# Sums of two duos made on H in PSUM, and an inverse root from one scan

## The chip, the cores and the metric

One Trainium2 chip, all 8 cores. Each core works on 8 of the 64 graphs and shares nothing with the others. The metric is the device time of the slowest core, in microseconds (us).

## What is computed

For each of 64 graphs x is 128 x 128 (nodes by features) and adj holds a relation 0 to 4 for each pair of nodes. First a graph layer, then a chain of 30 small steps:

```python
xn = layernorm(x)                                   # eps 1e-5, no weights
h  = einsum('rbnm,bmd->rbnd', adj == r (r = 1..4), xn)
x1 = x + einsum('rbnd,rdo->bno', h, weight) + bias
h  = layernorm(x1)
for _ in range(30):
    h = h + 0.01 * tanh(h)
    h = h * sigmoid(h)                              # silu
    h = layernorm(h) * ln_w + ln_b
    h = einsum('bsc,dc->bsd', h, W) + b
out = x1 + h
```

## The kernel before

The 8 graphs of a core are 4 duos of 2 (j = 0 to 3), and duos 0, 1 and duos 2, 3 are the two waves that share a root computation. Engines are TensorE (PE), VectorE (DVE), ScalarE (ACT), GpSimd (POOL) and SyncE (SP, which issues the DMAs). Every engine runs its own list in order and waits on semaphores; the order is written out by hand.

**Ahead of the steps.** Normalisation of x (`root_steps(0, w, ...)`), relation masks, `gather` and `weigh` on TensorE make x1 in PSUM, `add_gnn(j)` (L499) adds x and the bias, `x1_stats(j)` takes the statistics (L400). The layer norm's weights are folded into one matrix w_eff and one row b_row, by way of w_cent, two transposes (L640, L641), `b_raw` (L531) and `b_row` (L535). `first_h(j)` (L509) writes the first H of a duo. On VectorE the order is: add_gnn(0), add_gnn(1) with their statistics, root of wave 0, w_cent, first_h(0), first_h(1), b_raw, add_gnn(2), statistics, b_row, add_gnn(3), statistics, root of wave 1, first_h(2), first_h(3). On TensorE it is: ..., weigh(4), weigh(5), the two transposes, weigh(6), weigh(7) (8 matmul records each, L609), then a wait for w_eff and b_raw, then the steps with 10 warming matmuls in front of the first T. GpSimd makes x1b = x1 + b_raw for the end (L307) as soon as b_raw is there.

**A step** (H is 100 times h, so that H + tanh is the sum wanted):

- ScalarE: T = tanh(H) for duos 0 to 3 (L365); G = silu(sum) for duos 0 to 3 (L370); the copy of the transposed G out of PSUM for duos 0 to 3 (L374); V = result x root for graphs 3 and 5 (L382)
- TensorE: for duos 0 and 3 the sum H + T as two matmuls with the identity into PSUM (L653 for H, L657 for T); the transposes of G (L662); the products with w_eff (L668), which go to PSUM banks 4 to 7 (graphs 3 and 5: banks 1 and 2)
- VectorE: the sum U = H + T of duos 1 and 2 (L545); the statistics of G (L400); the roots of both waves, four small operations each (L419, L427, L430, L434), interleaved; the new H = result x root + b_row of graphs 1, 0, 2, 4, 7, 6 (L561)
- GpSimd: the new H = V + b_row of graphs 3 and 5 (L314)

A fp32 matmul of 128 columns (or 256) appears in the profile as two records; a transpose as one. H, T, U, G, V lie in SBUF. The sum of duos 0 and 3 lies in `u_ps[j]`, which is the region `gt_ps[j]`, the first 256 columns of bank j; the transposed G is written there too.

The inverse root of a wave is made for 4 graphs at a time: L419 adds eps to the variances, L427 makes a first guess y by integer arithmetic on the bits, the scan L430 makes d = v y y - 1, and the scan L434 evaluates a polynomial of degree 4 in d and multiplies by y. A scan runs over 4 blocks of 9 elements.

Of the kernel before, what the change touches and what calls it, by code (L numbers as in the profile page):

```python
# [65 lines left out]
BLOCK = 9  # L66
SCAN = WAVE * BLOCK
V_AT, Y_AT, D_AT, ONES_AT, Y_TERM_AT, ROOT_AT = 0, 1, 2, 3, 6, 6
ROOT_OPS = 4
# [26 lines left out]
SUM_BY_PE = (0, 3)  # L96
# [5 lines left out]
def build(nc, x, adj_t, gw, gb, ln_w, ln_b, fw, fb, out):  # L102
    ctx = ExitStack()
    with ctx:
# [27 lines left out]
        zeros = sb("zeros", [P, P])  # L132

# [13 lines left out]
        H = sb("H", [P, DUOS, DUO, P])  # L147
# [9 lines left out]
        factors_terms = sb("factors_terms", [P, WAVES, 2 * SCAN + BLOCK + 3])  # L157
        d_block = sb("d_block", [P, WAVES, SCAN])
# [23 lines left out]
        u_ps = gt_ps  # L182
# [9 lines left out]
        warm_ps = ps[:, 3, 0:P]  # L192
# [32 lines left out]
        root_op = sems("root_op", WAVES)  # L225
        h_ready = sems("h_ready", DUOS)
# [43 lines left out]
        @block.gpsimd  # L270
        def _(pool):
            nc.gpsimd.memset(ident[:], 0.0).then_inc(zeroed, 1)
            nc.gpsimd.memset(factors_terms[:], 0.0).then_inc(zeroed, 1)
            nc.gpsimd.memset(coefs[:], 0.0).then_inc(zeroed, 1)
            pool.wait_ge(zeroed, 3)
            nc.gpsimd.affine_select(out=ident[:], in_=ident[:], compare_op=ALU.not_equal, fill=1.0, base=0,
                                    pattern=[[-1, P]], channel_multiplier=1).then_inc(ident_ready, 1)

            for w in range(WAVES):
                nc.gpsimd.memset(blocks(factors_terms[:, w, 0:SCAN])[:, :, ONES_AT:Y_TERM_AT], 1.0)  # L280
                nc.gpsimd.memset(blocks(factors_terms[:, w, SCAN:2 * SCAN])[:, :, D_AT], -1.0)
            for i, factor in enumerate(ROOT_FACTORS):
                for k, c in enumerate(QUARTIC):
                    last = nc.gpsimd.memset(blocks(coefs[:, i])[:, :, Y_AT + k], c * factor * math.sqrt(P))
            last.then_inc(scan_ready, 1)

            pool.wait_ge(adj_loaded[1], 16)
            nc.gpsimd.tensor_copy(adj_b[:, PER_WAVE:], adj_in[:, PER_WAVE:]).then_inc(adj_cast[1], 1)

            def with_bias(j):  # L290
                nc.gpsimd.tensor_tensor(xg[:, j], x_in[:, j], gb_row[:].unsqueeze(1).to_broadcast([P, DUO, P]),
                                        ALU.add).then_inc(xg_ready[j], 1)

            pool.wait_ge(weights_loaded, 16 * N_WEIGHT_DMAS)
            for loaded in x_loaded:
                pool.wait_ge(loaded, 16)
            for j in range(PER_WAVE):
                with_bias(j)
            nc.gpsimd.tensor_tensor(fw_w[:], fw_sb[:], lnw_row[:], ALU.mult).then_inc(fw_scaled, 1)
            nc.gpsimd.tensor_tensor(fw_b[:], fw_sb[:], lnb_row[:], ALU.mult).then_inc(fw_scaled, 1)  # L300
            for j in range(PER_WAVE, DUOS):
                with_bias(j)

            pool.wait_ge(b_raw_ready, 1)
            for j in range(DUOS):
                pool.wait_ge(x1_ready[j], 1)
                nc.gpsimd.tensor_tensor(x1b[:, j], x1[:, j], b_raw[:].unsqueeze(1).to_broadcast([P, DUO, P]),  # L307
                                        ALU.add).then_inc(x1b_ready[j], 1)

            def add_bias(i, g):  # L310
                j, e = divmod(g, DUO)
                final = i == STEPS - 1
                pool.wait_ge(scaled[g], i + 1)
                nc.gpsimd.tensor_tensor((o_sb if final else H)[:, j, e], V[:, j, e],  # L314
                                        x1b[:, j, e] if final else b_row[:], ALU.add).then_inc(biased[g], 1)

            pool.wait_ge(b_row_ready, 1)
            for i in range(STEPS):
                for g in BY_ACT:
                    add_bias(i, g)  # L320
# [3 lines left out]
        def _(act):  # L324
# [35 lines left out]
            def tanh(i, j):  # L360
                act.wait_ge(h_ready[j], i + 1)
                for g in BY_ACT:
                    if g // DUO == j and i > 0:
                        act.wait_ge(biased[g], i)
                nc.scalar.activation(T[:, j], H[:, j], ACT.Tanh, scale=1.0 / HSCALE).then_inc(tanh_ready[j], 1)  # L365

            def silu(i, j):
                act.wait_ge(sum_ready[j], i + 1)
                source = u_ps[j] if j in SUM_BY_PE else U[:, j]
                nc.scalar.activation(G[:, j], source, ACT.Silu, scale=1.0 / HSCALE).then_inc(silu_ready[j], 1)  # L370
# [22 lines left out]
        def _(dve):  # L393
            stt, tt, ts = nc.vector.scalar_tensor_tensor, nc.vector.tensor_tensor, nc.vector.tensor_scalar

            nc.vector.memset(zeros[:], 0.0).then_inc(zeros_ready, 1)

# [13 lines left out]
            def root_step(n, w, k):  # L411

                first, second = factors_terms[:, w, 0:SCAN], factors_terms[:, w, SCAN:2 * SCAN]
                v = blocks(second)[:, :, V_AT]
                if k == 0:
                    dve.wait_ge(stats_ready[w], (n + 1) * PER_WAVE)
                    if n == 0 and w == 0:
                        dve.wait_ge(scan_ready, 1)
                    ts(v, moment(w, 2), P * EPS, None, ALU.add).then_inc(root_op[w], 1)  # L419
                elif k == 1:  # L420
                    dve.wait_ge(root_op[w], root_ops(n - 1) + 1)

                    apart = SCAN + Y_TERM_AT - Y_AT
                    y = factors_terms[:, w, Y_AT:Y_AT + 2 * apart].rearrange("p (a b) -> p a b", a=2)
                    y = y[:, :, 0:SCAN].rearrange("p a (g k) -> p a g k", k=BLOCK)[:, :, :, 0:2]
                    v4 = v.unsqueeze(1).unsqueeze(3).to_broadcast([P, 2, WAVE, 2])
                    ts(y.bitcast(I32), v4.bitcast(I32), -0.5, MAGIC, ALU.mult, ALU.add).then_inc(root_op[w], 1)  # L427
                elif k == 2:
                    dve.wait_ge(root_op[w], root_ops(n - 1) + 2)
                    nc.vector.tensor_tensor_scan(d_block[:, w], first, second, 0.0, ALU.mult, ALU.add).then_inc(  # L430
                        root_op[w], 1)
                else:
                    dve.wait_ge(root_op[w], root_ops(n - 1) + 3)
                    nc.vector.tensor_tensor_scan(root[:, w], d_block[:, w], coefs[:, factor_of(n)], 0.0, ALU.mult,  # L434
                                                 ALU.add).then_inc(root_op[w], 1)
# [42 lines left out]
            root_steps(0, 0, 0, 3)  # L478
# [8 lines left out]
            for r in range(R):  # L487
                root_step(0, 1, r)
                masks(1, (r,))
# [15 lines left out]
            def first_h(j):  # L505
                wait_root(1, j // PER_WAVE)
                for e in range(DUO):
                    g = j * DUO + e
                    last = ts(H[:, j, e], x1[:, j, e], mean_of(g), root_of(g), ALU.subtract, ALU.mult)  # L509
                last.then_inc(h_ready[j], 1)  # L510
# [14 lines left out]
            root_step(1, 0, 3)  # L525
# [12 lines left out]
            root_steps(1, 1, 0, 3)  # L538
# [4 lines left out]
            def add_tanh(i, j):  # L543
                dve.wait_ge(tanh_ready[j], i + 1)
                tt(U[:, j], H[:, j], T[:, j], ALU.add).then_inc(sum_ready[j], 1)  # L545

# [4 lines left out]
            def result(i, g):  # L551
# [9 lines left out]
                done = stt(out=(o_sb if final else H)[:, j, e], in0=result_ps(g), scalar=root_of(g),  # L561
# [6 lines left out]
            for i in range(STEPS):  # L568
# [9 lines left out]
                for k in range(3):  # L578
# [3 lines left out]
                root_step(n, 1, 3)  # L582
# [5 lines left out]
        def _(pe):  # L588
# [52 lines left out]
            nc.tensor.transpose(bt_ps, b_sum[:].to_broadcast([P, P]), ident[:]).then_inc(w_turned, 1)  # L641
            weigh(6)
            weigh(7)

            pe.wait_ge(w_eff_ready, 1)
            pe.wait_ge(b_raw_ready, 1)

            def h_plus_tanh(i, j):

                pe.wait_ge(h_ready[j], i + 1)  # L650
                if i > 0:
                    pe.wait_ge(gt_ready[j], i)
                nc.tensor.matmul(u_ps[j], ident[:], H[:, j], start=True, stop=False)  # L653
                if i == 0 and j == 0:
                    warm_up(WARM_BEFORE_STEPS)
                pe.wait_ge(tanh_ready[j], i + 1)
                nc.tensor.matmul(u_ps[j], ident[:], T[:, j], start=False, stop=True).then_inc(sum_ready[j], 1)  # L657

            def turn(i, j):
                pe.wait_ge(silu_ready[j], i + 1)  # L660
                for e in range(DUO):
                    last = nc.tensor.transpose(gt_ps[j][:, e], G[:, j, e], ident[:])  # L662
                last.then_inc(turned[j], 1)

            def linear(i, j):
                pe.wait_ge(gt_ready[j], i + 1)
                for e in range(DUO):
                    last = nc.tensor.matmul(result_ps(j * DUO + e), g_t[:, j, e], w_eff[:], start=True, stop=True)  # L668
                last.then_inc(mm_ready[j], 1)

            for i in range(STEPS):
                for j in SUM_BY_PE:
                    h_plus_tanh(i, j)
# [35 lines left out]
```

## Time and profile before

| | us |
|---|---|
| median of 3 runs | 178.62 (177.56 to 178.91) |
| span of the profiled execution, slowest core (core 2) | 175.6 |
| spans of the 8 cores in it | 171.8 to 175.6 |
| TensorE matmul / VectorE / ScalarE / GpSimd busy, core 2 | 164.3 / 158.1 / 140.4 / 36.0 |

The span runs from the first to the last instruction of a core; the device time of a run is some 3 us longer than the profiled span. A matmul's duration in the profile is its time through the array, and the next one starts earlier than it ends, so a busy TensorE isn't TensorE at its peak. Instructions on VectorE and ScalarE overlap by about 0.1 us in the same way.

### The profile page before, as it was taken

Reading aid. Unit: us, or ns where it says so; the run is one execution under the profiler, and the core shown is the slowest. Engines: PE = TensorE matmul, PEld = TensorE weight load, DVE = VectorE, ACT = ScalarE, POOL = GpSimd, SP = SyncE. Lnnn points to the kernel's source line nnn. Section 1 sums busy time; section 2 is a strip of 40 time slices with the busy share of each in tenths; the row PEclk is TensorE's granted clock in tenths of the full one; section 3 lists DMA queues with packets and bytes.
Section 4 is the critical chain, followed back from the end, with each engine's and each line's share of the span. In section 5 each row is a group of like instructions: output and inputs, shape, how many; then the busy total and the mean of one; then the engine's idle time right before and its main releaser. Section 6 shows DMA issues by size and latency. Waiting matters only on the chain.

```text
span 175.6 us, 3800 instructions; the slowest of 8 cores (171.8 to 175.6 us)
## 1 busy us (share of the span) xinstructions
PE 164.3 (94%) x1084; PEld 133.9 (76%) x1084; DVE 158.1 (90%) x665; ACT 140.4 (80%) x441; POOL 36.0 (21%) x103
## 2 busy tenths in 40 slices
PE   7687889999999999999999999999999999999970
PEld 7464878878777787888877778888888777787860
DVE  1974999999999999999999999999999999999990
ACT  3593338888899888888889988888888999888860
POOL 4106531211122222222112222222211122222220
PEclk9999999999999999999999999999999999999996
DMA  4710000000000000000000000000000000000003
GB/s 122 204 37 10 6 0 2 0 6 0 2 0 4 0 0 4 0 4 0 0 0 6 0 2 0 4 2 0 0 0 4 2 2 0 4 0 0 2 3 120
DMA packets 1893, 2.41 MB, mean 14 GB/s; under 512 B 208, under 2 KB 1104, under 8 KB 1872
## 3 DMA queue, kind: packets, MB, share of 16 engines
q1 hardware_dynamic: 1872, 2.16, 4.2%
q8 instruction: 9, 0.15, 0.3%
q14 instruction: 12, 0.10, 0.2%
HBM read 1.64 MB, written 0.52 MB: 12 GB/s over the span
## 4 chain that ended last, share of the span: by engine, by line
PE 80%; DVE 6%; DMA 5%; SPq 2%; ACT 2%; issue 1%; POOL 0%; DVEq 0%
PE ps L668 31%; PE ps L657 18%; PE ps L653 15%; PE ps L662 15%; DMA fb_row<-in_L_ffn_b 5%; DVE st L400 2%; ACT T L365 1%; SPq L246 1%; PE ps L609 1%; DVE factors_terms L427 1%; SPq L257 1%; DVE H L509 1%; DVE o_sb L561 1%; DVE root L434 1%; DVE x L499 0%
## 5 line engine op out<-in xcount | busy, mean ns | idle before, releaser
L668 PE MATMUL ps<-w_eff,g_t 128*128 128x128 f32 x480 | 61.2, 281 | 0.0
L668 PEld LDWEIGHTS ps<-w_eff,g_t 128*128 128x128 f32 x480 | 55.8, 192 | 1.9
L314 POOL TENSOR_TENSOR H<-V,b_row 128x128 f32<-128x128 f32 x58 | 26.1, 455 | 116.3 <-ACT V L382 116.3
L561 DVE SCALAR_TENSOR_TENSOR H<-ps,root,b_row 128x128 f32<-128x128 f32 x174 | 49.6, 341 | 0.0
L400 DVE BATCH_NORM_STATS2 st<-G 128x6 f32<-128x256 f32 x120 | 45.1, 424 | 4.4 <-ACT G L370 2.3
L365 ACT ACTIVATE T<-H 128x256 f32<-128x256 f32 x120 | 43.2, 407 | 4.8 <-DVE H L509 3.9
L657 PE MATMUL ps<-T,ident 128*128 128x256 f32 x120 | 41.8, 430 | 0.1
L653 PE MATMUL ps<-H,ident 128*128 128x256 f32 x120 | 38.6, 403 | 0.5 <-DVE H L509 0.5
L374 ACT COPY g_t<-ps 128x256 f32<-128x256 f32 x120 | 35.9, 396 | 0.0
L382 ACT ACTIVATE V<-ps,root 128x128 f32<-128x128 f32 x60 | 22.0, 367 | 15.0 <-PE ps L668 12.6
L662 PE MATMUL ps<-ident,G 128*128 128x128 f32 x240 | 32.3, 278 | 0.0
L662 PEld LDWEIGHTS ps<-ident,G 128*128 128x128 f32 x240 | 27.6, 140 | 4.7
L657 PEld LDWEIGHTS ps<-T,ident 128*128 128x128 f32 x120 | 17.8, 188 | 15.2 <-ACT T L365 15.2
L545 DVE TENSOR_TENSOR U<-H,T 128x256 f32<-128x256 f32 x60 | 23.8, 421 | 0.4 <-ACT T L365 0.2
L653 PEld LDWEIGHTS ps<-H,ident 128*128 128x128 f32 x120 | 17.9, 188 | 6.4 <-DVE H L561 5.5
L370 ACT ACTIVATE G<-ps 128x256 f32<-128x256 f32 x60 | 22.4, 373 | 0.0
L370 ACT ACTIVATE G<-U 128x256 f32<-128x256 f32 x60 | 21.3, 404 | 0.0
L434 DVE TENSOR_TENSOR_SCAN root<-d_block,coefs 128x36 f32<-128x36 f32 x64 | 14.6, 228 | 0.1
L430 DVE TENSOR_TENSOR_SCAN d_block<-factors_terms 128x36 f32<-128x36 f32 x64 | 14.1, 220 | 0.1
L427 DVE TENSOR_SCALAR factors_terms<-factors_terms 128x16 int32<-128x16 int32 x64 | 11.2, 175 | 0.1
L419 DVE TENSOR_SCALAR factors_terms<-st 128x4 f32<-128x4 f32 x64 | 10.6, 165 | 0.2
L609 PEld LDWEIGHTS ps<-gw_s,h_sb 128*128 128x128 f32 x64 | 7.6, 192 | 1.6 <-ACT h_sb L345 1.3
(49 smaller groups left out, 66.7 us busy)
## 6 DMA issues: line engine op xcount, KB each, us to landing
adj_in<-in_adj SPq DMA_DIRECT2D x2, 256.0 KB, 4.4
out<-o_sb SPq DMA_DIRECT2D x2, 256.0 KB, 3.5
x_in<-in_x SPq DMA_DIRECT2D x2, 128.0 KB, 3.0
x_in<-in_x SPq DMA_DIRECT2D x1, 256.0 KB, 5.1
gw_sb<-in_L_gnn_weight SPq DMA_DIRECT2D x1, 256.0 KB, 5.8
fw_sb<-in_L_ffn_W SPq DMA_DIRECT2D x1, 64.0 KB, 4.8
gb_row<-in_L_gnn_bias SPq DMA_DIRECT2D x1, 64.0 KB, 7.1
lnw_row<-in_L_ffn_ln_w SPq DMA_DIRECT2D x1, 64.0 KB, 8.2
```

The lines of the kernel that those rows point to most:

```text
L314: nc.gpsimd.tensor_tensor((o_sb if final else H)[:, j, e], V[:, j, e], x1b[:, j, e] if final else b_row[:], ALU.add).then_inc(biased[g], 1)
L365: nc.scalar.activation(T[:, j], H[:, j], ACT.Tanh, scale=1.0 / HSCALE).then_inc(tanh_ready[j], 1)
L370: nc.scalar.activation(G[:, j], source, ACT.Silu, scale=1.0 / HSCALE).then_inc(silu_ready[j], 1)
L374: nc.scalar.copy(g_t[:, j], gt_ps[j]).then_inc(gt_ready[j], 1)
L382: nc.scalar.activation(V[:, j, e], result_ps(g), ACT.Copy, scale=root_of(g)).then_inc(scaled[g], 1)
L400: nc.vector.bn_stats(st[:, j], src[:, j].rearrange("p g c -> p c g")).then_inc(stats_ready[j // PER_WAVE], 1)
L545: tt(U[:, j], H[:, j], T[:, j], ALU.add).then_inc(sum_ready[j], 1)
L561: done = stt(out=(o_sb if final else H)[:, j, e], in0=result_ps(g), scalar=root_of(g), in1=x1b[:, j, e] if final else b_row[:], op0=ALU.mu ...
L653: nc.tensor.matmul(u_ps[j], ident[:], H[:, j], start=True, stop=False)
L657: nc.tensor.matmul(u_ps[j], ident[:], T[:, j], start=False, stop=True).then_inc(sum_ready[j], 1)
L662: last = nc.tensor.transpose(gt_ps[j][:, e], G[:, j, e], ident[:])
L668: last = nc.tensor.matmul(result_ps(j * DUO + e), g_t[:, j, e], w_eff[:], start=True, stop=True)
```

## The change

- For duos 0 and 3 H lies in PSUM, in the region where the sum was made (`gt_ps[j]`). VectorE writes the new H there, tanh reads it there, and TensorE adds T onto it with one matmul (`add_tanh`, start=False). The matmul of H with the identity is gone. Duos 1 and 2 keep H in SBUF.
- TensorE adds to a PSUM element only if an earlier matmul has opened it for adding. In the loop the transposes of the step before do this. Ahead of the first step a small matmul of zeros does (`open_for_sum`, one row, 256 columns, fp16): for duo 0 behind weigh(7), for duo 3 behind the wait for w_eff and b_raw. `first_h(0)` and `first_h(3)` wait for it.
- The transposes of a duo are one group (start only at the first), and the warming matmuls go to bank 4.
- The root has three operations in place of four: L419's successor writes v to 4 places of each of the 4 blocks, L427's successor writes the guess to 5 x 2 places of each, and one scan over 4 x 16 elements evaluates the polynomial in v y y (its coefficients, `IN_POWERS`, are computed on the host) and multiplies by y.
- In the loop the root operations interleave as k1 of wave 0, k0 of wave 1, scan of wave 0, k1 of wave 1, then the result of graph 1, then the scan of wave 1.

```diff
-BLOCK = 9
+DEGREE = len(QUARTIC) - 1
+V_AT, Y_AT, ONE_AT, ROOT_AT = 1, 2, 3 * DEGREE + 1, 3 * DEGREE + 2
+BLOCK = 3 * DEGREE + 4
 SCAN = WAVE * BLOCK
-ROOT_OPS = 4
+ROOT_OPS = 3
...
-        u_ps = gt_ps
+        H = [gt_ps[j] if j in SUM_ON_H else H_sb[:, j] for j in range(DUOS)]
...
-                    ts(v, moment(w, 2), P * EPS, None, ALU.add).then_inc(root_op[w], 1)
+                    ts(of_graph[:, :, V_AT:V_AT + 3 * DEGREE:3], moment(w, 2).unsqueeze(2).to_broadcast([P, WAVE, DEGREE]),
+                       P * EPS, None, ALU.add).then_inc(root_op[w], 1)
...
+                    y = of_graph[:, :, Y_AT - 1:Y_AT - 1 + 3 * (DEGREE + 1)].rearrange("p g (a b) -> p g a b", b=3)
+                    v = of_graph[:, :, V_AT].unsqueeze(2).unsqueeze(3).to_broadcast([P, WAVE, DEGREE + 1, 2])
+                    ts(y[:, :, :, 1:3].bitcast(I32), v.bitcast(I32), -0.5, MAGIC, ALU.mult, ALU.add).then_inc(
                         root_op[w], 1)
                 else:
-                    dve.wait_ge(root_op[w], root_ops(n - 1) + 3)
-                    nc.vector.tensor_tensor_scan(root[:, w], d_block[:, w], coefs[:, factor_of(n)], 0.0, ALU.mult,
+                    dve.wait_ge(root_op[w], root_ops(n - 1) + 2)
+                    nc.vector.tensor_tensor_scan(root[:, w], factors[:, w], coefs[:, factor_of(n)], 0.0, ALU.mult,
                                                  ALU.add).then_inc(root_op[w], 1)
...
             def first_h(j):
                 wait_root(1, j // PER_WAVE)
+                if j in SUM_ON_H:
+                    dve.wait_ge(opened[j], 1)
                 for e in range(DUO):
                     g = j * DUO + e
-                    last = ts(H[:, j, e], x1[:, j, e], mean_of(g), root_of(g), ALU.subtract, ALU.mult)
+                    last = ts(H[j][:, e], x1[:, j, e], mean_of(g), root_of(g), ALU.subtract, ALU.mult)
...
-                for k in range(3):
+                for k in range(ROOT_OPS - 1):
                     root_step(n, 0, k + 1)
                     root_step(n, 1, k)
                 result(i, 1)
-                root_step(n, 1, 3)
+                root_step(n, 1, ROOT_OPS - 1)
...
+            def open_for_sum(j):
+
+                nc.tensor.matmul(H[j], no_rows[0:1, 0:P], no_rows[0:1, :], start=True, stop=True).then_inc(opened[j], 1)
+
             weigh(6)
             weigh(7)
+            pe.wait_ge(x1_ready[0], 1)
+            pe.wait_ge(zeros_ready, 2)
+            open_for_sum(0)
 
             pe.wait_ge(w_eff_ready, 1)
             pe.wait_ge(b_raw_ready, 1)
-
-            def h_plus_tanh(i, j):
-
-                pe.wait_ge(h_ready[j], i + 1)
-                if i > 0:
-                    pe.wait_ge(gt_ready[j], i)
-                nc.tensor.matmul(u_ps[j], ident[:], H[:, j], start=True, stop=False)
+            open_for_sum(3)
+
+            def add_tanh(i, j):
+
                 if i == 0 and j == 0:
+                    pe.wait_ge(h_ready[j], 1)
                     warm_up(WARM_BEFORE_STEPS)
                 pe.wait_ge(tanh_ready[j], i + 1)
-                nc.tensor.matmul(u_ps[j], ident[:], T[:, j], start=False, stop=True).then_inc(sum_ready[j], 1)
+                nc.tensor.matmul(H[j], ident[:], T[:, j], start=False, stop=True,
+                                 skip_group_check=True).then_inc(sum_ready[j], 1)
```

## Rows read from the trace of the kernel before

**Rows 1.** The page of core 2: engines' busy time; the chain that ended last.

```profile
PE 164.3 (94%) x1084; PEld 133.9 (76%) x1084; DVE 158.1 (90%) x665; ACT 140.4 (80%) x441; POOL 36.0 (21%) x103
...
PE 80%; DVE 6%; DMA 5%; SPq 2%; ACT 2%; issue 1%; POOL 0%; DVEq 0%
```

**Rows 2.** Instructions of line L382 (V, ScalarE): duration min/median/max, first and last start.

```profile
L382 ACT ACTIVATE V<-ps,root x60: 367/367/369, 28.3 to 169.7; 128x128 f32<-128x128 f32 x60
```

**Rows 3.** Stretch, us, busy of PE, PEld, DVE, ACT, POOL; then clock, DMA, GB/s.

```profile
80.00:120.00 40.00, 40.00 (x268) 32.58 (x267) 38.79 (x167) 35.89 (x117) 7.20 (x16) 1.00 0.00 1
```

**Rows 4.** Who waited for whom, 40 to 165 us: total us, times, longest.

```profile
PEld ps L657 <- ACT T L365: 13.1, 51, 0.5
ACT V L382 <- PE ps L668: 10.9, 26, 0.4
...
DVE st L400 <- ACT G L370: 2.3, 15, 0.2
```

**Rows 5.** Timeline, 90 to 96 us: start, us, instructions merged, idle time before.

```profile
91.77 0.81 ACT L382 ACTIVATE V<-ps,root 128x128 f32<-128x128 f32 x2 [0.42 <-PE ps L668]
...
92.02 1.36 DVE L561 SCALAR_TENSOR_TENSOR H<-ps,root,b_row 128x128 f32<-128x128 f32 x5
92.22 0.90 POOL L314 TENSOR_TENSOR H<-V,b_row 128x128 f32<-128x128 f32 x2 [3.94 <-ACT V L382]
...
92.48 1.45 ACT L365 ACTIVATE T<-H 128x256 f32<-128x256 f32 x4
...
93.84 0.36 ACT L370 ACTIVATE G<-ps 128x256 f32<-128x256 f32 x1
...
93.98 0.70 PE L657 MATMUL ps<-T,ident 128*128 128x256 f32 x2
94.10 0.71 ACT L370 ACTIVATE G<-U 128x256 f32<-128x256 f32 x2
...
94.72 0.38 ACT L370 ACTIVATE G<-ps 128x256 f32<-128x256 f32 x1
95.00 1.20 ACT L374 COPY g_t<-ps 128x256 f32<-128x256 f32 x4
...
95.44 0.81 PE L668 MATMUL ps<-w_eff,g_t 128*128 128x128 f32 x5
95.65 0.16 DVE L427 TENSOR_SCALAR factors_terms<-factors_terms 128x16 int32<-128x16 int32 x1
```

**Rows 6.** Timeline of ScalarE, 93.20 to 93.25 us: the third tanh of the step.

```profile
93.21 0.42 ACT L365 ACTIVATE T<-H 128x256 f32<-128x256 f32 x1
```

**Rows 7.** Groups of instructions by line and shape, 40 to 165 us: busy us, mean ns.

```profile
L370 ACT ACTIVATE G<-ps 128x256 f32<-128x256 f32 x52 | 19.4, 373 | 0.0
...
L370 ACT ACTIVATE G<-U 128x256 f32<-128x256 f32 x52 | 18.5, 404 | 0.0
...
L434 DVE TENSOR_TENSOR_SCAN root<-d_block,coefs 128x36 f32<-128x36 f32 x52 | 11.8, 228 | 0.0
```

**Rows 8.** Timeline, 19 to 26 us, core 2: the last work ahead of the steps.

```profile
19.25 1.11 DVE L509 TENSOR_SCALAR H<-x,st,root 128x128 f32<-128x128 f32 x4
...
19.66 1.95 PE L609 MATMUL ps<-gw_s,h_sb 128*128 128x128 f32 x16
...
20.64 2.80 POOL L307 TENSOR_TENSOR x1b<-x,b_raw 128x256 f32<-128x256 f32 x4 [2.11 <-DVE b_raw L531]
...
22.85 0.63 DVE L427 TENSOR_SCALAR factors_terms<-factors_terms 128x16 int32<-128x16 int32 x1
...
24.05 1.11 DVE L509 TENSOR_SCALAR H<-x,st,root 128x128 f32<-128x128 f32 x4
```

**Rows 9.** The same on core 0: first_h(0) in the timeline, matmuls of TensorE alone.

```profile
19.83 1.11 DVE L509 TENSOR_SCALAR H<-x,st,root 128x128 f32<-128x128 f32 x4
...
20.74 1.95 PE L609 MATMUL ps<-gw_s,h_sb 128*128 128x128 f32 x16
```

**Rows 10.** Busy time by stretch, core 0, ahead of the steps (columns as in Rows 3).

```profile
12.00:16.00 4.00, 4.00 (x24) 3.91 (x24) 2.33 (x10) 2.61 (x6) 1.86 (x3) 0.65 0.21 23
```

## What the change does to the time: the prediction

> **What bounds the kernel now.** I read the engines' busy time and the chain that ended last first. TensorE is busy 94% of the span and holds 80% of the chain, VectorE is busy 90% [rows 1]. Both say "TensorE", and both mislead, because a queue of matmuls that starts late and runs without a gap looks the same as one that is the bound. So I went on to the steps. The 60 activations of L382, two in each of the 30 steps, start between 28.3 and 169.7 us [rows 2]. The second of a step starts 0.45 us behind the first (two of them end 0.81 us after the first starts, and one lasts 367 ns [rows 2, 5]), so one step takes (169.7 - 0.45 - 28.3) / 29 = 4.86 us. Thirty steps are 146 of the 175.6 us. What happens once before them counts once, what happens in a step counts 30 times.
>
> VectorE is busy 38.79 of 40 us in the middle of the loop [rows 3], so it is idle 1.21 us in 8.2 steps, or 0.15 us a step, and the waits name the reason: statistics that wait for G of ScalarE [rows 4]. It is nearly full, but it does wait. TensorE waits as well: its loads behind T stand idle for ScalarE at L365, 13.1 us in 51 waits [rows 4].
>
> Now one step in order of time [rows 5]. V for graphs 3 and 5 (ScalarE, 91.77 to 92.58); its bias on GpSimd, two additions until 92.22 + 0.90 = 93.12; tanh of duo 2, which needs the second of them, at 93.21 [rows 6]; tanh of duo 3, the last of the four, ends at 92.48 + 1.45 = 93.93; TensorE's add of T for duo 3 at 93.98, done at 94.68; silu of duo 3 at 94.72; copy of duo 0 at 95.00, done at about 95.37; the first L668 at 95.44. The twelve matmuls for duos 0 to 2 then release V of graph 5, and the ring closes. From 93.21 to 95.37 ScalarE has no gap. In this ring the two matmuls of L653 for a duo do not occur: when T of duo 3 is ready, H has long been added. The identity matmul of H is work of an engine that would otherwise wait. So I take the bound to be the ring ScalarE, TensorE (L668), ScalarE, GpSimd, and ScalarE.
>
> **The change part by part.** *H matmuls (L653) removed.* 120 records of 403 ns, some 0.9 us of TensorE a step. What hides them: T of duo 0 and T of duo 3 come from ScalarE at a time of their own. After the change TensorE waits there. Worth 0.
>
> *Tanh of duos 0 and 3 reads PSUM.* ScalarE's silu takes 373 ns from PSUM and 404 from SBUF [rows 7], and the next activation starts 94.10 - 93.84 = 0.26 us behind one that reads PSUM, against (94.72 - 94.10) / 2 = 0.31 behind one that reads SBUF [rows 5]. Duo 0's tanh lies ahead of the wait for GpSimd and gains nothing. Duo 3's lies in the ring: by way of T and TensorE the gain is 0.03 to 0.04 us, by way of the queue of ScalarE 0.05. I take 0.04 a step, between 0.015 (if a tanh keeps half its time) and 0.05: 30 x 0.04 = 1.2 us gained, bounds 0.5 to 1.5.
>
> *VectorE writes H into PSUM.* Four of the six results of a step now go to PSUM. No VectorE row of before writes there. The nearest rows are ScalarE's two prices for a place, 31 ns apart [rows 7]: 0 to 0.04 us each, 0 to 0.16 a step. The cover: the six results end at 92.02 + 1.36 = 93.38, and tanh of duo 3 starts at 93.93 - 0.40 = 93.53 [rows 5], 0.15 us later. With what the roots give back (next) the cover is 0.3 us. So it costs nothing, unless one write costs 0.08 us more; beyond that four times the excess is paid in each step. The Trainium skill (Perfetto Trace Analysis, Optimizing Scalar/DVE Operations) gives VectorE some 60 ns of access overhead on SBUF and 125 on PSUM; by that the four writes would cost 0.26 us, still under the cover, and the sum would stay.
>
> *One scan for two.* Each wave loses one scan of 36 elements (228 ns [rows 7], some 0.14 us of VectorE's time since neighbours overlap). The other scan grows to 64 elements. Bounds: no growth, and growth in proportion, 228 x 64/36 = 405 ns; I take +0.06 from the fixed part that short instructions show (a TENSOR_SCALAR of 16 elements lasts 0.16 us [rows 5]), so 64 ns over 36 elements, hence +0.05 for 28 more. The two integer and float operations ahead of it write 16 and 40 elements in place of 4 and 16: +0.04. Net for two waves about -0.15 to -0.2 us of VectorE a step. Where does it go? The step's statistics still wait for G, and V waits for L668 and not for the root (10.9 us over 26 steps [rows 4]), so VectorE only waits longer for G. Worth 0 a step, and it widens the cover above.
>
> *The opening matmul and its wait.* This is the term that costs. first_h(0), which follows w_cent on VectorE at 19.25, now waits for opened[0], and TensorE issues open_for_sum(0) behind weigh(6) and weigh(7), whose 16 matmuls run from 19.66 to 21.61 [rows 8]. With 0.18 us for the small matmul and the signal, first_h(0) starts at 21.79 and not at 19.25: 2.54 us of waiting VectorE. Queued behind it are all that remains before the steps: b_raw, x1 of duos 2 and 3, their statistics, the root of wave 1, first_h(2) and first_h(3). Tanh of duo 2 in step 0 waits for first_h(2). GpSimd's x1b waits for b_raw, so it moves along.
>
> GpSimd's four x1b additions run from 20.64 to 23.44, and L427, 0.16 us in a step, takes 0.63 us there and ends at 23.48, just behind them [rows 5, 8]. The Trainium skill (SBUF — State Buffer, Who interferes with whom) has VectorE's two-port forms and GpSimd take one port pair in turn, the later one blocked for the whole instruction; the trace agrees (0.63 us, ended 0.04 behind GpSimd). Since x1b starts behind b_raw as before, L427 again ends with it, whenever VectorE gets there. Only one scan less stands between L427 and first_h(2): 24.05 - 23.48 = 0.57 us becomes 0.36. So core 2 loses 2.54 - 0.21 = 2.3 us. On core 0 first_h(0) starts at 19.83 and the 16 matmuls of weigh(6) and weigh(7) end at 20.74 + 1.95 = 22.69 [rows 9]: 3.0 us of wait, some 2.6 net. I take 2.4, bounds 2.0 (if L427 no longer meets GpSimd, less 0.3) to 2.7.
>
> *The rest.* Root of the first normalisation, memsets, no_rows: ahead of 14.7 us, where the chain stands on the bias row's DMA (5% of the chain [rows 1]); worth 0. At the end graph 5's bias on GpSimd and the output DMA close the kernel as before: 0.
>
> **The sum.** +2.4 - 1.2 = +1.2 us. The span would go from 175.6 to 176.8. The runs' median is 178.62, 3.0 above the span of the profiled execution; I keep this distance: 179.8 us.
>
> **The rivals.** *A, TensorE or VectorE is the bound after all.* For it: 80% of the chain and 97% busy in the loop [rows 1, 3]. Against it: the waits of [rows 4], and ScalarE's gapless stretch. VectorE would then give 0.2 us a step (TensorE more, until VectorE stops it): -6 + 2.4, so 175.0 us. This is the case on the other side. Chance 0.14.
> *B, the new wait is paid and the ring gains nothing*, because tanh doesn't run like silu or T's add sets the pace: +2.4, 181.0 us. Chance 0.13.
> *C, the clock.* TensorE now idles some 1.3 us between the opening of duo 0 and b_raw, and again until T of duo 3. On core 0 of before the granted clock was 0.65 on average between 12 and 16 us [rows 10], so part of that stretch ran at the lower level, 1.2 GHz; in the loop of core 2 it is 1.00 [rows 3]. A half clock over the first step would add the streaming time of T's add and of the twelve L668 once more (0.4 + 1.3 us): +1.7 on top, 181.5 us. Chance 0.14.
> *D, a VectorE write to PSUM costs 0.13 us more* (as if it went at half rate over 128 elements): 4 x 0.13 - 0.3 = 0.22 us a step, 6.6 us, 186 us. It decides from 0.08 us a write. Chance 0.07.
> That the scan and the sum on H don't take place isn't in question; they are in the program.
>
> **How the numbers follow.** My forecast has 0.52; its own range is 2.0 to 2.7 less 0.5 to 1.5, so 179.1 to 180.8. The range takes in B and C and the spread of the three runs (177.56 to 178.91) and leaves out A and D: 178.3 to 181.7. One per cent is 1.8 us, about what a measurement of this kernel can tell from no change, so "slower" begins at 180.4. Faster: A, 0.14. Slower: B, C and D, 0.34; what of my own case lies above 180.4 is about what of B lies below. Same: 0.52.
>
> **What would show it.** In the trace of after: first_h(0) starts about 2.5 us later, behind the opening matmul, with VectorE idle for TensorE in front of it; a step of 4.82 us; T's add still starting 0.05 behind tanh; TensorE's busy share in the loop under 85%; VectorE waiting some 0.3 us a step for G; the six results within 0.15 us of their old length. I am wrong if the step is 4.7 or less (A), if the step is over 4.9 with results of more than 0.4 us each (D), if the granted clock falls between 21 and 29 us (C), or if first_h(0) doesn't wait.

## The result, and the profile after

The changed kernel takes 179.05 us (median of 20 runs) against 177.11 us for the kernel before, measured beside it: a ratio of 1.0103, 95% interval 1.0076 to 1.0131. The ratio leaves out the few runs in a slower state, in which the cores of one die show a lower granted clock, so it gives 1.8 us more where the two medians differ by 1.9. The prediction's sum was +1.2 us, a ratio of 1.007.

The two sides of the sum can be read apart. The 60 activations of V mark the steps; after the change their line is L385 (core 3, the slowest; its queue of TensorE looks like that of core 0 before):

```profile
L385 ACT ACTIVATE V<-ps,root x60: 367/367/368, 31.7 to 172.1; 128x128 f32<-128x128 f32 x60
```

First to last is 140.4 us, against 169.7 - 28.3 = 141.4 in [rows 2]: 1.0 us less for 29 steps, 0.034 a step. So the steps did become shorter, 4.86 to 4.825 us, on this core and on the seven others alike, and the first V came later. The time went up ahead of the steps. The timeline of that part, core 3 of the kernel after (first_h is L511, b_raw L532, the opening matmul L645, x1b L310, the root operations L422, L429, L433):

```profile
19.27 0.29 DVE L528 TENSOR_SCALAR w_cent<-fw_w,w_mean 128x128 f32<-128x128 f32 x1
...
20.38 1.95 PE L610 MATMUL ps<-gw_s,h_sb 128*128 128x128 f32 x16
...
22.26 0.28 PE L645 MATMUL ps<-no_rows 1*128 1x256 f16 x1
22.65 0.73 DVE L511 TENSOR_SCALAR ps<-x,st,root 128x128 f32<-128x128 f32 x2 [3.09 <-PE ps L645]
23.29 0.59 DVE L511 TENSOR_SCALAR H_sb<-x,st,root 128x128 f32<-128x128 f32 x2
...
24.16 2.80 POOL L310 TENSOR_TENSOR x1b<-x,b_raw 128x256 f32<-128x256 f32 x4 [6.58 <-DVE b_raw L532]
...
25.84 0.47 DVE L422 TENSOR_SCALAR factors<-st 128x16 f32<-128x16 f32 x1
26.34 0.66 DVE L429 TENSOR_SCALAR factors<-factors 128x40 int32<-128x40 int32 x1
...
27.03 0.29 DVE L433 TENSOR_TENSOR_SCAN root<-factors,coefs 128x64 f32<-128x64 f32 x1
27.36 0.60 DVE L511 TENSOR_SCALAR H_sb<-x,st,root 128x128 f32<-128x128 f32 x2
```

These answer to [rows 8, 9]. VectorE, which had gone from w_cent straight to first_h(0), stands idle for 3.09 us until the opening matmul behind the 16 of weigh(6) and weigh(7) is done. On cores 0, 2 and 7 this wait is 2.60 us, on the five others 3.08 to 3.09. The two root operations then last 0.47 and 0.66 us where 0.17 is usual, and the second ends at 27.00, 0.04 behind GpSimd's additions (24.16 + 2.80). From there to first_h(2) it is 0.36 us, where it was 0.57: the scan that is gone.

For the whole part, take w_cent to the first V on two cores whose TensorE was equally behind. On core 0 of the kernel before w_cent starts at 19.66, as the row of its timeline ahead of those in [rows 9] says, and V at 29.2: 9.5 us. Core 3 after has 31.7 - 19.27 = 12.4 us. So +2.9 there, -1.0 in the steps, +1.9 in all, close to the 1.8 of the ratio. The choice of cores matters little: over all eight, w_cent to the first V is 9.4 us before and 12.3 after on average. The spans of the two profiled executions, 175.6 and 175.8 us, hide this, because core 2 of the kernel before takes 175.6 - 169.7 = 5.9 us from the last V to its end in that execution, and core 3 after 175.8 - 172.1 = 3.7.

```profile
19.66 0.26 DVE L527 TENSOR_SCALAR w_cent<-fw_w,w_mean 128x128 f32<-128x128 f32 x1
```

and from the view of one line, core 0 of the kernel before:

```profile
L382 ACT ACTIVATE V<-ps,root x60: 367/367/369, 29.2 to 170.6; 128x128 f32<-128x128 f32 x60
```

In a step, core 3 after:

```profile
90.34 0.90 POOL L317 TENSOR_TENSOR H_sb<-V,b_row 128x128 f32<-128x128 f32 x2 [3.91 <-ACT V L385]
...
90.89 0.86 ACT L368 ACTIVATE T<-H_sb 128x256 f32<-128x256 f32 x2
...
91.65 0.37 ACT L368 ACTIVATE T<-ps 128x256 f32<-128x256 f32 x1
91.92 0.38 ACT L373 ACTIVATE G<-ps 128x256 f32<-128x256 f32 x1
92.07 0.30 PEld L663 LDWEIGHTS ps<-T,ident 128*128 128x128 f32 x2 [0.74 <-ACT T L368]
92.07 0.70 PE L663 MATMUL ps<-T,ident 128*128 128x256 f32 x2 [0.34 <-ACT T L368]
92.18 0.72 ACT L373 ACTIVATE G<-U 128x256 f32<-128x256 f32 x2
...
92.81 0.39 ACT L373 ACTIVATE G<-ps 128x256 f32<-128x256 f32 x1
93.09 1.20 ACT L377 COPY g_t<-ps 128x256 f32<-128x256 f32 x4
...
93.52 2.04 PE L679 MATMUL ps<-w_eff,g_t 128*128 128x128 f32 x16
```

The tanh of duo 3 (91.65) takes 0.37 us and silu follows after 0.27 us instead of 0.31. T's add still starts 0.05 us behind tanh, and TensorE now has nothing to do ahead of it: it idles 0.34 us. The tanh of duo 2, the second of the two at 90.89, starts at 90.89 + 0.86 - 0.42 = 91.33, 0.09 us behind GpSimd's end (90.34 + 0.90 = 91.24), as it did before (93.21 against 93.12 in [rows 5, 6]). It is GpSimd and not the tanhs in front that it follows, so a shorter tanh of duo 0 has nothing to give there. By stretch, and by shape (40 to 165 us), of the same kernel:

```profile
80.00:120.00 40.00, 34.72 (x236) 28.06 (x234) 38.65 (x151) 35.45 (x116) 8.00 (x18) 1.00 0.00 1
```

```profile
L404 DVE BATCH_NORM_STATS2 st<-G 128x6 f32<-128x256 f32 x104 | 39.3, 423 | 3.1
...
L562 DVE SCALAR_TENSOR_TENSOR ps<-ps,root,b_row 128x128 f32<-128x128 f32 x104 | 34.3, 351 | 0.9
...
L368 ACT ACTIVATE T<-H_sb 128x256 f32<-128x256 f32 x52 | 21.7, 417 | 1.0 <-POOL H_sb L317 0.3
...
L368 ACT ACTIVATE T<-ps 128x256 f32<-128x256 f32 x52 | 19.3, 371 | 0.0
...
L562 DVE SCALAR_TENSOR_TENSOR H_sb<-ps,root,b_row 128x128 f32<-128x128 f32 x52 | 15.6, 342 | 0.0
...
L433 DVE TENSOR_TENSOR_SCAN root<-factors,coefs 128x64 f32<-128x64 f32 x52 | 14.9, 286 | 0.0
```

TensorE's busy time fell from 40.00 to 34.72 of 40 us and the step only by 0.7%. That is a share of 87%, where under 85% was forecast. VectorE's busy time hardly changed: 38.65 against 38.79.

### The profile page after: what moved, and what is told of

Same layout as the page of the kernel before. It is cut to its first block, busy times and chain, and to the rows that moved or that the text cites. A ratio compares the mean times of both kernels' runs of the same rounds, so it can differ in the third digit from the quotient of the medians.

```text
span 175.8 us, 3444 instructions; the slowest of 8 cores (174.6 to 175.8 us)
## 1 busy us (share of the span) xinstructions
PE 146.6 (83%) x966; PEld 119.0 (68%) x966; DVE 156.5 (89%) x602; ACT 139.1 (79%) x441; POOL 36.2 (21%) x101
## 4 chain that ended last, share of the span: by engine, by line
PE 58%; ACT 27%; DVE 5%; issue 4%; DMA 3%; SPq 0%; DVEq 0%
PE ps L679 24%; ACT T L368 20%; PE ps L670 15%; PE ps L663 12%; ACT V L385 6%; PE ps L610 4%; DMA adj_in<-in_adj 3%; PE ps L598 3%; DVE st L404 1%; DVE ps L511 1%; DVE H_sb L511 1%; DVE mask L471 1%; SPq L250 0%; DVE root L433 0%; DVE factors L429 0%
## 5 line engine op out<-in xcount | busy, mean ns | idle before, releaser
L679 PE MATMUL ps<-w_eff,g_t 128*128 128x128 f32 x480 | 61.2, 281 | 0.0
L679 PEld LDWEIGHTS ps<-w_eff,g_t 128*128 128x128 f32 x480 | 55.8, 191 | 1.8
L317 POOL TENSOR_TENSOR H_sb<-V,b_row 128x128 f32<-128x128 f32 x58 | 26.1, 454 | 115.2 <-ACT V L385 115.2
L562 DVE SCALAR_TENSOR_TENSOR ps<-ps,root,b_row 128x128 f32<-128x128 f32 x116 | 38.2, 351 | 1.0
L385 ACT ACTIVATE V<-ps,root 128x128 f32<-128x128 f32 x60 | 22.0, 367 | 14.9 <-PE ps L679 12.5
L368 ACT ACTIVATE T<-H_sb 128x256 f32<-128x256 f32 x60 | 24.9, 416 | 5.0 <-DVE H_sb L511 3.7
L546 DVE TENSOR_TENSOR U<-H_sb,T 128x256 f32<-128x256 f32 x60 | 25.1, 425 | 1.0 <-ACT T L368 0.5
L368 ACT ACTIVATE T<-ps 128x256 f32<-128x256 f32 x60 | 22.3, 371 | 2.8 <-DVE ps L511 2.8
L433 DVE TENSOR_TENSOR_SCAN root<-factors,coefs 128x64 f32<-128x64 f32 x64 | 18.3, 286 | 0.1
L562 DVE SCALAR_TENSOR_TENSOR H_sb<-ps,root,b_row 128x128 f32<-128x128 f32 x58 | 17.4, 342 | 0.0
L422 DVE TENSOR_SCALAR factors<-st 128x16 f32<-128x16 f32 x64 | 11.2, 175 | 0.2
L429 DVE TENSOR_SCALAR factors<-factors 128x40 int32<-128x40 int32 x64 | 11.0, 172 | 0.1
L610 PE MATMUL ps<-gw_s,h_sb 128*128 128x128 f32 x64 | 8.5, 291 | 0.0
```

The source lines that it names most:

```text
L317: nc.gpsimd.tensor_tensor(o_sb[:, j, e] if final else H[j][:, e], V[:, j, e], x1b[:, j, e] if final else b_row[:], ALU.add).then_inc(biase ...
L368: nc.scalar.activation(T[:, j], H[j], ACT.Tanh, scale=1.0 / HSCALE).then_inc(tanh_ready[j], 1)
L385: nc.scalar.activation(V[:, j, e], result_ps(g), ACT.Copy, scale=root_of(g)).then_inc(scaled[g], 1)
L546: tt(U[:, j], H[j], T[:, j], ALU.add).then_inc(sum_ready[j], 1)
L562: done = stt(out=o_sb[:, j, e] if final else H[j][:, e], in0=result_ps(g), scalar=root_of(g), in1=x1b[:, j, e] if final else b_row[:], op0 ...
L610: last = nc.tensor.matmul(y_ps[j][:, e], h_sb[:, g, r], gw_s[:, r], start=(r == 0), stop=(r == R - 1))
```

## The experiments

The theory: the change loses because first_h(0), and with it all of VectorE, waits for an opening matmul queued behind 16 others; it gains in the steps because the tanh of duo 3 reads PSUM, and for no other reason. The rivals: the loss is somewhere else ahead of the steps (dearer writes to PSUM, the root, the clock); the gain is that of TensorE's removed matmuls, or of VectorE's removed scan.

**The wait alone, on the kernel before.**

```diff
+            dve.wait_ge(y_summed, GRAPHS)
             first_h(0)
             first_h(1)
```

> The kernel before with one wait more: first_h(0) on VectorE waits until weigh(7) is done, as the opening matmul made it wait, and nothing else of the change. Theory: first_h(0) moves by about 2.5 to 2.9 us, GpSimd's x1b and the root of wave 1 move along, the step stays 4.86 us; +2.3 to 2.7 us, ratio 1.012 to 1.017. Rival (the changed kernel loses its time to something else ahead of the steps, such as the writes to PSUM): less than +1 us, ratio below 1.006.

Ratio 1.0171 (1.0114 to 1.0229, four runs), so +3.0 us, with an interval from 2.0 to 4.1: the middle lies just above the 2.3 to 2.7 expected. The same 0.47 and 0.65 us appear in the root's operations, here with the old root, on core 6:

```profile
22.28 1.11 DVE L509 TENSOR_SCALAR H<-x,st,root 128x128 f32<-128x128 f32 x4 [2.81 <-PE ps L610]
...
25.35 0.47 DVE L419 TENSOR_SCALAR factors_terms<-st 128x4 f32<-128x4 f32 x1
25.85 0.65 DVE L427 TENSOR_SCALAR factors_terms<-factors_terms 128x16 int32<-128x16 int32 x1
...
27.07 1.11 DVE L509 TENSOR_SCALAR H<-x,st,root 128x128 f32<-128x128 f32 x4
```

```profile
L382 ACT ACTIVATE V<-ps,root x60: 367/368/372, 31.3 to 172.7; 128x128 f32<-128x128 f32 x60
```

The trace is sharper than the ratio. The steps are as before (141.4 us). On this core w_cent starts at 19.21 and the first V at 31.3, 12.1 us later, against 9.5 on core 0 of the kernel before: the wait by itself costs 2.6 us, more than the 1.9 that the same rows give for the whole change. The rest of the change gives 0.7 us back: 1.0 less in the steps, 0.3 more ahead of them. The two ratios alone would not show it, as their intervals overlap.

**The opening matmul ahead of the queue.** The changed kernel, with the opening of duo 0 in front of the transposes:

```diff
+            pe.wait_ge(x1_ready[0], 1)
+            pe.wait_ge(zeros_ready, 2)
+            open_for_sum(0)
             pe.wait_ge(w_cent_ready, 1)
...
             weigh(6)
             weigh(7)
-            pe.wait_ge(x1_ready[0], 1)
-            pe.wait_ge(zeros_ready, 2)
-            open_for_sum(0)
```

> The changed kernel with one edit: the opening matmul of duo 0 stands ahead of the two transposes and of weigh(6) and weigh(7) on TensorE. Theory (the change loses its time to first_h(0), which waits for an opening matmul behind 16 others): VectorE no longer idles for TensorE in front of first_h(0) (it did 3.1 us on core 3), all that follows moves up by about 2.6 us, the step stays at 4.825 us, and the kernel takes about 0.8 us less than before the change: ratio 0.994 to 0.998. Rival (the loss is in the dearer writes to PSUM, in the root's operations that meet GpSimd, or in TensorE's clock): the wait moves elsewhere and the ratio stays above 1.004.

Ratio 0.9951 (0.9922 to 0.998). One matmul moved turns a loss of 1% into a gain of 0.5%. One part of the expectation missed: the wait is shorter, not gone. Core 4, timeline (here L641 is the opening matmul):

```profile
20.17 0.28 PE L641 MATMUL ps<-no_rows 1*128 1x256 f16 x1
...
20.56 0.73 DVE L511 TENSOR_SCALAR ps<-x,st,root 128x128 f32<-128x128 f32 x2 [1.09 <-PE ps L641]
```

TensorE is still busy with weigh(4) and weigh(5) when w_cent is done, so 1.09 us of the wait remains on this core, the slowest; by core it is between nothing and 1.09 us.

**One duo at a time.** Only duo 3 keeps H in PSUM; duo 0 is as before and needs no opening:

```diff
-SUM_ON_H = (0, 3)
+SUM_ON_H = (3,)
+SUM_BY_PE = (0,)
...
-            open_for_sum(0)
...
+                if j in SUM_BY_PE:
+                    pe.wait_ge(h_ready[j], i + 1)
+                    if i > 0:
+                        pe.wait_ge(gt_ready[j], i)
+                    nc.tensor.matmul(gt_ps[j], ident[:], H[j], start=True, stop=False)
```

> The changed kernel, but only duo 3 keeps H in PSUM; duo 0 is as before (H in SBUF, two matmuls with the identity), so first_h(0) has no opening matmul to wait for. Theory (only the tanh of duo 3 lies in the ring that sets the step, and it gains by reading PSUM): the step is 4.825 us, as with both duos, against 4.86; nothing waits ahead of the steps; ratio 0.992 to 0.997. Rival (each matmul of H that is taken away gives half of the gain): step 4.84 us, ratio near 0.997.

Ratio 0.99 (0.9869 to 0.993), just below the 0.992 to 0.997 expected: a gain of 1.8 us, of which the steps account for 1.0. Where the rest comes from is not shown; the interval begins at a gain of 1.2 us. And the mirror image, only duo 0 in PSUM, on top of the early opening:

> The kernel of open_early, but only duo 0 keeps H in PSUM; duo 3 is as before the change. Theory (duo 0's tanh lies ahead of the wait for GpSimd and outside the ring): the step is 4.86 us again, though one of the two matmuls of H is gone. Rival (each duo gives half of the gain): 4.84 us.

The V lines of the two, duo 3 only (core 5) and duo 0 only (core 4), one fence each:

```profile
L386 ACT ACTIVATE V<-ps,root x60: 367/369/371, 28.8 to 169.3; 128x128 f32<-128x128 f32 x60
```

```profile
L386 ACT ACTIVATE V<-ps,root x60: 367/368/368, 30.0 to 171.4; 128x128 f32<-128x128 f32 x60
```

140.5 us against 141.4. Each kernel drops one of the two matmuls of H; only the one whose tanh lies in the ring gets the whole 0.034 us a step, the other nothing. The one run of duo 0 only took 177.1 us, the kernel before beside it 177.06.

**The removed matmuls put back.** The kernel of the early opening, with an identity matmul of 256 columns for each of duos 0 and 3 in front of T's add, as L653 was, into a bank that nobody reads at that time:

```diff
+                pe.wait_ge(h_ready[j], i + 1)
+                if i > 0:
+                    pe.wait_ge(gt_ready[1], i)
+                    pe.wait_ge(scaled[3], i)
+                nc.tensor.matmul(gt_ps[1], ident[:], xg[:, j], start=True, stop=True)
                 pe.wait_ge(tanh_ready[j], i + 1)
```

> The kernel of open_early with the two identity matmuls of 256 columns per step put back in front of the adds of T, writing 256 columns of another bank that nothing reads (results unchanged). Theory (these matmuls were hidden behind the wait for tanh): the step stays at 4.82 to 4.83 us. Rival (TensorE's removed matmuls gave the 0.034 us a step): the step is 4.86 us again.

V from 29.2 to 169.7 us on core 4, and TensorE as full as before (its one run took 175.55 us, the kernel before beside it 176.85):

```profile
L385 ACT ACTIVATE V<-ps,root x60: 367/367/368, 29.2 to 169.7; 128x128 f32<-128x128 f32 x60
```

```profile
80.00:120.00 40.00, 40.00 (x268) 32.52 (x267) 38.55 (x150) 35.81 (x118) 7.20 (x16) 1.00 0.00 1
```

140.5 us: the gain stays with the matmuls back in. TensorE at 100% busy with the shorter step, and at 87% without: its share said nothing about the bound.

**The root alone.** The kernel before with only the new root.

```diff
-ROOT_OPS = 4
+ROOT_OPS = 3
...
-                for k in range(3):
+                for k in range(ROOT_OPS - 1):
                     root_step(n, 0, k + 1)
                     root_step(n, 1, k)
```

> The kernel before with the new root (three operations, one scan) and nothing else of the change. Theory (VectorE's time isn't the bound, it waits for ScalarE in each step): step 4.86 us as before, and some 0.2 us less ahead of the steps; ratio 0.996 to 1.001. Rival (VectorE is the bound of the step and what it saves is the gain): step 4.825 us or less, ratio below 0.994.

Ratio 0.9991 (0.9965 to 1.0016). VectorE has 38.36 us of busy time in the 40 us of the loop (core 7) and the step is 4.86 us: no gain in the steps, and the 0.2 us ahead of them can't be told from nothing.

```profile
80.00:120.00 40.00, 40.00 (x266) 32.61 (x265) 38.36 (x148) 35.92 (x117) 7.19 (x16) 1.00 0.00 1
```

```profile
L383 ACT ACTIVATE V<-ps,root x60: 367/368/372, 28.9 to 170.3; 128x128 f32<-128x128 f32 x60
```

**A version beyond both: GpSimd's additions out of the way.** On top of duo 3 only, x1b is made in steps 1 to 4:

```diff
-            pool.wait_ge(b_raw_ready, 1)
-            for j in range(DUOS):
-                pool.wait_ge(x1_ready[j], 1)
+            def make_x1b(i, j):
+                pool.wait_ge(silu_ready[0], i + 2)
...
                 for g in BY_ACT:
                     add_bias(i, g)
+                if i < DUOS:
+                    make_x1b(i, i)
```

> The kernel duo3_only with GpSimd's four x1b additions moved out of the part ahead of the steps: one in each of the steps 1 to 4, behind the bias additions and a wait for G of duo 0. Theory (the root operations of wave 1 are held up by GpSimd, as the 0.42 us of the first of them in duo3_only and the 0.63 us of L427 before the change show): both take under 0.2 us, the steps begin 0.25 to 0.5 us sooner, step unchanged; ratio 0.986 to 0.990. Rival (the hold-up has another cause, or the additions disturb the steps): no gain over duo3_only's 0.990.

Ratio 0.9874 (0.9831 to 0.9918), 174.8 us. The root operations of wave 1, core 2:

```profile
23.00 0.18 DVE L424 TENSOR_SCALAR factors<-st 128x16 f32<-128x16 f32 x1
23.21 0.18 DVE L431 TENSOR_SCALAR factors<-factors 128x40 int32<-128x40 int32 x1
```

Both are at 0.18 us, so GpSimd was what held them. The V line of the same core, where w_cent starts at 19.35:

```profile
L387 ACT ACTIVATE V<-ps,root x60: 367/368/368, 28.3 to 168.7; 128x128 f32<-128x128 f32 x60
```

From w_cent to the first V it is 8.9 us, against 9.4 on core 5 of the kernel with duo 3 only (19.33 to 28.8), and the steps are as short as there. So the traces show the 0.25 to 0.5 us that were expected. In the times it does not stand out: the intervals of the two ratios overlap. Against the kernel before the gain of 1.3% is clear.

## Why the prediction came out as it did

- **The bound** was read rightly: the ring through ScalarE, L668, V, GpSimd. The restored matmuls and the root alone leave the step where the theory had it, and the rival that TensorE or VectorE is the bound (A) falls. That the ring passes the tanh of duo 3 is shown by the two kernels with one duo each; its other members are read from who waited for whom and were not changed by an experiment.
- **Tanh from PSUM**: 0.04 us a step and 1.2 us in all were forecast, 0.034 and 1.0 measured. The duration fell from 407 ns (the group of T of the kernel before, 40 to 165 us) to 371:

```profile
L365 ACT ACTIVATE T<-H 128x256 f32<-128x256 f32 x102 | 36.6, 407 | 0.7 <-issue 0.3
```

  Silu of duo 3 starts at 92.81, just behind T's add (92.07 + 0.70), as it did before (94.72 behind 93.98 + 0.70), so the way through TensorE sets the pace, which was the smaller of the two estimates. That duo 0's tanh gains nothing held too.
- **The new wait** was put at 2.4 us net, with bounds of 2.0 and 2.7, and measured at 2.9 on the core that decides, above its bound. This is the term that was mis-sized. Its mechanism is right in its parts: the queue in front of the opening, GpSimd's additions that move along, 0.57 us that become 0.36. It was too small on both cores that the prediction worked out, so the choice of core isn't the reason: 2.3 us for core 2, where w_cent and the first V of the two kernels give (31.0 - 19.11) - (28.3 - 19.07) = 2.7, and 2.6 for core 0, against 2.9. Core 2 before, then after:

```profile
19.07 0.26 DVE L527 TENSOR_SCALAR w_cent<-fw_w,w_mean 128x128 f32<-128x128 f32 x1
```

```profile
19.11 0.29 DVE L528 TENSOR_SCALAR w_cent<-fw_w,w_mean 128x128 f32<-128x128 f32 x1
```

```profile
L385 ACT ACTIVATE V<-ps,root x60: 367/367/368, 31.0 to 171.5; 128x128 f32<-128x128 f32 x60
```

  Two things were too small. From the end of the 16 matmuls to first_h(0) 0.18 us was assumed for the small matmul and its signal; on core 3 it is 22.65 - (20.38 + 1.95) = 0.32. And first_h's writes to PSUM were put at nothing, without a reason: two of its instructions take 0.73 us there against 0.59 to SBUF, once in first_h(0) and once in first_h(3), 0.26 us together. The two make 0.4 us, where 0.3 to 0.4 is missing; neither was tested by itself.
- **VectorE's writes to PSUM in the steps** cost 9 ns each (351 against 342) and were covered, as forecast; D falls.
- **The scan**: 286 ns for 64 elements, where 228 + 50 was assumed. The forecast that VectorE would wait some 0.3 us a step for G missed: ahead of the statistics it stands idle 3.1 us in the 125 us, 0.12 a step. The new root freed less of VectorE than the 0.15 to 0.2 us a step that were forecast. Busy time per step went from 38.79 x 4.86 / 40 = 4.71 us to 38.65 x 4.825 / 40 = 4.66, and the root alone gives the same 4.66 (38.36 x 4.86 / 40). Why it is 0.05 and not 0.15 was not followed up; as the bound lies elsewhere, it cost nothing.
- **B and C**: the ring did gain, so B falls. C came true on one core of eight and cost next to nothing. On core 3 the granted clock was 1.00 from 20 to 30 us in spite of TensorE's new gaps:

```profile
20.00:24.00 4.00, 2.54 (x22) 2.23 (x21) 1.35 (x6) 0.74 (x3) 0.00 (x0) 1.00 0.00 0
24.00:26.00 2.00, 1.77 (x15) 1.67 (x16) 1.90 (x7) 0.33 (x1) 1.84 (x3) 1.00 0.01 4
26.00:28.00 2.00, 1.35 (x11) 0.95 (x9) 1.90 (x6) 0.00 (x1) 0.96 (x2) 1.00 0.00 0
28.00:30.00 2.00, 0.93 (x6) 0.83 (x7) 1.94 (x6) 1.78 (x6) 0.00 (x0) 1.00 0.00 0
```

  On core 7, after the same gap of 1.69 us between the opening of duo 0 and that of duo 3, it fell to the lower of its two levels (1.2 GHz):

```profile
22.00:24.00 2.00, 0.94 (x6) 0.84 (x7) 1.97 (x8) 0.80 (x2) 1.01 (x2) 0.91 0.01 4
24.00:26.00 2.00, 2.00 (x11) 2.00 (x11) 1.86 (x5) 0.00 (x0) 1.79 (x3) 0.50 0.00 0
26.00:28.00 2.00, 1.91 (x11) 1.50 (x9) 1.96 (x7) 0.95 (x3) 0.00 (x0) 0.74 0.00 0
```

  The prediction named such a fall as a sign of being wrong; it happened, and the time of the kernel hardly shows it. The warming matmuls took most of the slow stretch (4.12 us in place of 2.50), and full clock was back ahead of the first L679. From w_cent to the first V this core has 30.6 - 18.59 = 12.0 us, against 11.9 on core 2, whose wait is equally long: 0.1 us, not the 1.7 that a slow first step would have cost. In the traces of the kernel before and of the experiments no core's clock falls in this stretch; why it fell on this core and not on the seven others stays open.

- **The absolute time**: 179.8 us were forecast for 179.05. The start, the median of three runs, was 1.5 us above the 177.11 of twenty, and the sum was some 0.6 us too small. The two errors go against each other, so that the time came so close is in part luck. The profiled run of the kernel after took 177.93 us with a longest span of 175.8, so 2.1 us lie around the span, as in the other runs on record, and not 3.0; this did not enter the difference.

## What to carry to other kernels

Where a change adds a condition to an instruction (here an opening matmul), look at what stands in front of it in the other engine's queue, and at everything behind the waiting instruction in its own: a matmul of 0.28 us held VectorE up for 3.1 us by its place alone, and moving it turned the loss into a gain. In a loop, find the ring by asking of each instruction whether its inputs were ready before its engine was; here TensorE was 100% busy, and 13% of that busy time could go without the loop noticing. Apply a change only where the ring passes: H of duo 3 in PSUM gives the whole gain in the steps, H of duo 0 only the wait ahead of them.

## What was not expected of the hardware

- What a write to PSUM costs VectorE differs between two of its instructions. TENSOR_SCALAR with its input in SBUF takes 404 to 413 ns to PSUM and 340 to 347 to SBUF, some 64 ns more. SCALAR_TENSOR_TENSOR with its input in PSUM takes 351 and 342. From start to start the first take 0.73 - 0.41 = 0.32 us to PSUM and 0.60 - 0.34 = 0.26 to SBUF. The Trainium skill (Perfetto Trace Analysis, Optimizing Scalar/DVE Operations) gives some 60 ns of the engine's time for access to SBUF and 125 for PSUM; the 0.06 us between the starts here agree with that difference. The second instruction's 9 ns do not. That an input already in PSUM hides the price of the output would explain this, but no run here tests it, and that the first agrees in size does not show its cause.

The line views, of the kernel before (all eight to SBUF) and after (the four to PSUM):

```profile
L509 DVE TENSOR_SCALAR H<-x,st,root x8: 340/342/347, 19.2 to 24.8; 128x128 f32<-128x128 f32 x8
```

```profile
L511 DVE TENSOR_SCALAR ps<-x,st,root x4: 404/406/413, 22.7 to 28.2; 128x128 f32<-128x128 f32 x4
```

- The first root operation is held by GpSimd too, not only the integer one. On core 3 after it ended just behind one of GpSimd's four additions and the next operation just behind the following one: 0.47 and 0.66 us in a row, 0.18 and 0.18 with the additions moved away.
